# Attention scores in single-bank units: two alternating PSUM banks, twelve units per group instead of eight

**Trace summary.** The page is one execution under the profiler, slowest core; times in us unless marked ns, Lnnn a source line. Parts: engine busy times, 40 slices in busy tenths (PEclk is TensorE's granted clock), DMA queues, the critical chain, the costliest instruction groups (busy, mean ns, idle before and its releaser), DMA issues. The chain is left out here.

```text
span 1442.6 us, 29613 instructions
## 1 busy us (share of the span) xinstructions
PE 1137.3 (79%) x9888; PEld 635.6 (44%) x9937; DVE 893.2 (62%) x1843; ACT 754.8 (52%) x1212; POOL 410.6 (28%) x537
## 2 busy tenths in 40 slices
PE   3348788888888887888878741999999379997996
PEld 1224345344444443444434321444444167775774
DVE  4664465766657666576634344666666857774785
ACT  1526466465674665747635422343343057775784
POOL 4126302203122032121310202010011057665674
PEclk8568999999999999999979865999999679998998
DMA  4061430524405334153232122353353057765773
GB/s 153 29 175 39 111 104 13 180 74 106 139 19 161 103 83 132 49 154 110 67 101 71 60 103 80 118 205 126 124 201 119 31 192 242 238 196 181 233 245 119
DMA packets 84908, 179.88 MB, mean 125 GB/s; under 512 B 11505, under 2 KB 34289, under 8 KB 81780
## 3 DMA queue, kind: packets, MB, share of 16 engines
q1 hardware_dynamic: 66260, 117.84, 26.8%
q0 software_dynamic: 18592, 61.33, 13.5%
HBM read 110.57 MB, written 71.63 MB: 126 GB/s over the span
## 5 line engine op out<-in xcount | busy, mean ns | idle before, releaser
L847 DVE TENSOR_REDUCE mx<-ps_s 128x2 f32<-128x256 f32 (+3 forms) x256 | 209.8, 819 | 141.6 <-PE ps_s L1021 140.6
L649 ACT ACTIVATE pT<-ps_s,escale 128x1024 f32<-128x1024 f32 (+3 forms) x256 | 203.7, 796 | 173.7 <-PE ps_s L1052 172.7
L1019 PE MATMUL ps_s<-big 96*128 96x384 f16 (+3 forms) x512 | 138.5, 322 | 65.4 <-DVE mx L847 41.2
L1050 PE MATMUL ps_s<-big 101*128 101x256 f16 (+3 forms) x512 | 137.8, 321 | 41.4 <-DMA big<-mT 21.4
L1859 DVE COPY big<-f_ew 128x1024 int32 (+1 forms) x156 | 110.0, 706 | 35.4 <-PE f_ps L2008 19.4
L479 POOL TENSOR_TENSOR parts<-qk,parts 128x512 f16<-128x512 f32 x64 | 74.5, 1164 | 200.4 <-ACT parts L609 200.2
L2008 PE MATMUL f_ps<-f_xgT,big 128*128 128x128 f16 x1872 | 121.6, 223 | 6.0 <-ACT f_xgT L1560 6.0
L2020 PE MATMUL f_ps<-big,f_gp 128*128 128x512 f16 x468 | 115.2, 382 | 0.7 <-DVE f_gp L1865 0.7
L2008 PEld LDWEIGHTS f_ps<-f_xgT,big 128*128 128x128 f16 x1872 | 112.0, 100 | 6.5 <-issue 6.1
L1019 PEld LDWEIGHTS ps_s<-big 96*128 96x128 f16 x512 | 51.8, 102 | 139.4 <-DVE mx L847 74.5
L1466 POOL DMA_INDIRECT f_ring<-token_rows,f_from_i x72 | 86.2, 1198 | 88.7 <-DVE f_to_i L1849 45.7
(11 more groups left out here) (301 smaller groups left out, 2093.6 us busy)
## 6 DMA issues: line engine op xcount, KB each, us to landing
big<-qk_rows SPq DMA_DIRECT2D x96, 256.0 KB, 5.3
qk_rows<-parts SPq DMA_DIRECT2D x64, 256.0 KB, 5.6
token_rows<-f_ring SPq DMA_DIRECT2D x8, 1088.0 KB, 5.3
h_rows<-h SPq DMA_DIRECT2D x8, 1024.0 KB, 4.4
wstage<-h_rows SPq DMA_DIRECT2D x8, 1024.0 KB, 8.1
h_rows<-wstage SPq DMA_DIRECT2D x32, 256.0 KB, 4.3
token_rows<-x2p SPq DMA_DIRECT2D x32, 256.0 KB, 2.1
f_ring<-token_rows SPq DMA_DIRECT2D x8, 1024.0 KB, 6.9
```

Source lines behind the costliest of these rows:

```text
L649: nc.scalar.activation(pT[:, k % 2, 2 * q:2 * q + 2, 0:w], ps_s2[:, :, 0:w], ACT.Exp, scale=escale[:, 0:1]).then_inc(p_ready[0], 1)
L847: nc.vector.tensor_reduce(mx[:, g % 2, i, 2 * q:2 * q + 2], ps_s1[:, :, 0:(i + 1) * P], axis=AX, op=ALU.max).then_inc(s1_read[0], 1)
L1019: nc.tensor.matmul(ps_s1[:, e, 0:(i + 1) * P], QS[0:KPARTS, g, j, i * P:(i + 1) * P], KS[0:KPARTS, g, j, 0:(i + 1) * P], start=True, stop= ...
L1050: nc.tensor.matmul(ps_s2[:, e, 0:w], KS[0:KPARTS + MROWS, g, j, s * P:(s + 1) * P], QS[0:KPARTS + MROWS, g, j, s * P:N], start=True, stop= ...
```

**Old kernel.**

| what | before |
|---|---|
| median of 3 runs | 1441.4 us (1441.15 to 1443.45) |
| profiled execution: its own time / span of the trace | 1444.5 / 1442.6 us |
| busy over the span: PE, DVE, ACT, POOL | 79%, 62%, 52%, 28% |
| busy in 400 to 500 us: PE, DVE, ACT | 84.58, 66.46, 62.47 us |
| busy in 600 to 700 us: PE, DVE, ACT | 83.66, 64.30, 64.72 us |
| granted TensorE clock in the same two stretches | 0.98, 0.98 of full speed |

**Computes.**

```python
qkv = _bitlinear(x, w_qkv).reshape(B, N, 3, H, D)
q, k, v = (qkv[:, :, 0], qkv[:, :, 1], qkv[:, :, 2])
attn = jnp.einsum('bnhd,bmhd->bhnm', q, k) * SCALE
causal = jnp.tril(jnp.ones((N, N), dtype=bool))
attn = jnp.where(causal, attn, NEG)
attn = jax.nn.softmax(attn, axis=-1)
out = jnp.einsum('bhnm,bmhd->bnhd', attn, v).reshape(B, N, C)
return _bitlinear(out, w_proj)
```

**Modification.** A unit is now what fits one bank: two heads side by side where a row has at most 256 columns, one head where it has 384 or 512. Units take the two banks in turn, and the writer of unit u waits for the reader of unit u - 2. A group has twelve units in place of eight pairs, so the reduction and the exponential of a long pair are two instructions. The semaphore counts, and what waits on them, follow.

```diff
+        UNITS = 12
...
+        def units(k, q, long):
+            first = k // NT * UNITS + ((0, 4, 8, 10) if long == 0 else (0, 2, 4, 8))[k % NT]
+            if k % NT in (long, long + 1):
+                return [(first + 2 * q + e, [2 * q + e]) for e in range(2)]
+            return [(first + q, [2 * q, 2 * q + 1])]
...
@@ ScalarE, scores_at
-                until(act, s2_ready, b, 2 * k + q + 1)
-                nc.scalar.activation(pT[:, k % 2, 2 * q:2 * q + 2, 0:w], ps_s2[:, :, 0:w], ACT.Exp,
-                                     scale=escale[:, 0:1]).then_inc(p_ready[0], 1)
+                for u, heads in units(k, q, 0):
+                    until(act, s2_ready, b, u + 1)
+                    nc.scalar.activation(pT[:, k % 2, heads[0]:heads[-1] + 1, 0:w],
+                                         ps_s2[:, u % 2, 0:len(heads) * w].rearrange("p (e n) -> p e n", n=w), ACT.Exp,
+                                         scale=escale[:, 0:1]).then_inc(p_ready[0], 1)
@@ VectorE, maxima_at
-                until(dve, s1_ready, b, 8 * g + 2 * i + q + 1)
-                nc.vector.tensor_reduce(mx[:, g % 2, i, 2 * q:2 * q + 2], ps_s1[:, :, 0:(i + 1) * P], axis=AX,
-                                        op=ALU.max).then_inc(s1_read[0], 1)
+                w = (i + 1) * P
+                for u, heads in units(NT * g + i, q, 2):
+                    until(dve, s1_ready, b, u + 1)
+                    nc.vector.tensor_reduce(mx[:, g % 2, i, heads[0]:heads[-1] + 1],
+                                            ps_s1[:, u % 2, 0:len(heads) * w].rearrange("p (e n) -> p e n", n=w), axis=AX,
+                                            op=ALU.max).then_inc(s1_read[0], 1)
@@ TensorE, maxima_at
-                if not (at_start(b) and g == 0 and i == 0 and q == 0):
-                    until(pe, s1_read, b, 8 * g + 2 * i + q)
-                for e in range(2):
-                    j = 2 * q + e
-                    nc.tensor.matmul(ps_s1[:, e, 0:(i + 1) * P], QS[0:KPARTS, g, j, i * P:(i + 1) * P],
-                                     KS[0:KPARTS, g, j, 0:(i + 1) * P], start=True, stop=False)
-                    last = nc.tensor.matmul(ps_s1[:, e, i * P:(i + 1) * P], identb[:, :], maskb[:, 0, :],
-                                            start=False, stop=True)
-                last.then_inc(s1_ready[0], 1)
+                w = (i + 1) * P
+                for u, heads in units(NT * g + i, q, 2):
+                    if not at_start(b) or u >= 2:
+                        until(pe, s1_read, b, u - 1)
+                    for e, j in enumerate(heads):
+                        nc.tensor.matmul(ps_s1[:, u % 2, e * w:(e + 1) * w], QS[0:KPARTS, g, j, i * P:(i + 1) * P],
+                                         KS[0:KPARTS, g, j, 0:w], start=True, stop=False)
+                        last = nc.tensor.matmul(ps_s1[:, u % 2, e * w + i * P:(e + 1) * w], identb[:, :], maskb[:, 0, :],
+                                                start=False, stop=True)
+                    last.then_inc(s1_ready[0], 1)
@@ TensorE, scores
-                if not (at_start(b) and k + q == 0):
-                    until(pe, p_ready, b, 2 * k + q)
...
+                for u, heads in units(k, q, 0):
+                    if not at_start(b) or u >= 2:
+                        until(pe, p_ready, b, u - 1)
...
@@ TensorE, values
-                until(pe, p_ready, b, 2 * k + 2)
+                until(pe, p_ready, b, units(k, 1, 0)[-1][0] + 1)
```

More of the change, by code:

```diff
@@ L218, in attention_phase @@
         stacked = [signal("stacked0", 16 * 6, "sp"), signal("stacked1", 16 * 6, "sp")]
-        s1_ready = signal("s1_ready", 32, "pe")
-        s1_read = signal("s1_read", 32, "dve")
+        s1_ready = signal("s1_ready", G * UNITS, "pe")
+        s1_read = signal("s1_read", G * UNITS, "dve")
         mm_ready = signal("mm_ready", G, "pool")
@@ L224, in attention_phase @@
         m_stacked = signal("m_stacked", 16 * G * HG, "sp")
-        s2_ready = signal("s2_ready", 32, "pe")
-        p_ready = signal("p_ready", 32, "act")
+        s2_ready = signal("s2_ready", G * UNITS, "pe")
+        p_ready = signal("p_ready", G * UNITS, "act")
         pv_done = signal("pv_done", 16, "pe")
@@ L354, in load_ahead @@
                 if k == 0:
-                    until(sp, s2_ready, B - 1, 32)
+                    until(sp, s2_ready, B - 1, G * UNITS)
                     for dst, src in ahead_loads:
@@ L375, in stack @@
                 if not at_start(b):
-                    until(sp, s2_ready, b - 1, 16 * (half + 1))
+                    until(sp, s2_ready, b - 1, 2 * UNITS * (half + 1))
                 for st, w, order in ((QS, 0, (0, 0, 1)), (KS, 1, (0, 1, 0))):
@@ L492, in group_at @@
             def group_at(b, g, back):
-                until(pool, s1_read, b, 8 * g + 8)
+                until(pool, s1_read, b, UNITS * (g + 1))
                 m = mx[:, g % 2, :, :]
@@ L1045, in scores @@
                     until(pe, m_stacked, b, 16 * HG * (g + 1))
-                if not (at_start(b) and k + q == 0):
-                    until(pe, p_ready, b, 2 * k + q)
[L1048 to L1054, removed]
+                for u, heads in units(k, q, 0):
+                    if not at_start(b) or u >= 2:
+                        until(pe, p_ready, b, u - 1)
+                    for e, j in enumerate(heads):
+                        nc.tensor.matmul(ps_s2[:, u % 2, e * w:(e + 1) * w], KS[0:KPARTS + MROWS, g, j, s * P:(s + 1) * P],
+                                         QS[0:KPARTS + MROWS, g, j, s * P:N], start=True, stop=False)
+                        last = nc.tensor.matmul(ps_s2[:, u % 2, e * w:e * w + P], identb[:, :], maskb[:, 1, :],
+                                                start=False, stop=True)
+                    last.then_inc(s2_ready[0], 1)
             def values(b, k):
```

**Effect.** The kernel needs nearly the same time, 0.35% less.

The changed kernel took 1440.53 us, the median of 20 runs (1432.46 to 1447.54), beside 1445.87 us of 20 runs before (1441.15 to 1453.91): ratio 0.9965, 95% interval 0.9948 to 0.9982. It is 5.3 us faster, where 30 were forecast.

The account below looks back on a forecast made before the run. The prediction took TensorE's instruction stream to set the pace in the attention loop. From 1441.4 us it took off 45 us of waits and added back 15, near 1411 us, with a range of 1392 to 1433.

Parts of the forecast that it names:

- TensorE's stream of instructions sets the pace: Attention loop, 300 to 700 us: TensorE busy about 85 of every 100 us, its idle time ending in waits for other engines.
- Three quarters of the 60 us go, about 45 us: First and second score products: waits for the row maximum (41.2 us) and exponential (18.7 us) were to shrink by this much.
- the slack: Two banks in turn: about one reduction (686 ns) and one head's products in long steps, a whole half step in short ones.
- Of 45 us I give back about 15: Part of the freed time returns as longer transfer waits, 24.0 and 21.4 us today, on chains of fixed length.
- the stacked operands' chain before the third group: Transfer chain of fixed length, starting from TensorE's own progress, expected to span five half steps of 32.
- The price of the split: 128 more instructions each on VectorE and ScalarE, about 19 and 32 us of busy time, mostly in those engines' free time.
- the 51 us of busy time: Extra work over the loop from splitting long pairs: about 19 us for reductions and 32 us for exponentials.
- The way to 1450 us: Long steps: if ScalarE and VectorE are locally slower, some 20 us land on the path; slower by over 0.2%: chance 0.09.

Follow-up runs that it names:

- the split alone: Kernel before, two banks still one buffer, reduction and exponential of a long pair each made two instructions, one per head: ratio 1.0021, 1446.35 us beside 1441.16.
- the maxima half alone: Kernel before, with only the first score product and the reduction for the maxima on single-bank units in turn: ratio 0.9887, 1427.56 us.
- the scores half: Kernel before, with only the second score product and the exponential on single-bank units in turn: ratio 0.9958, 1442.25 us beside 1446.76.

**Why the gain was a sixth of the forecast.**

**The main cause.** The change took 25.9 us from TensorE's waits for VectorE and ScalarE (59.9 to 34.0 us), where the forecast took 45. These 19.1 us are most of the 25 us by which the gain fell short of 30. Of the 25.9 us, 9.2 came back as longer waits for two transfers; in five sequences in the middle of the loop it was 6.1 of 11.0. In these five TensorE was also busy 5.1 us longer for the same products, at a granted clock of 0.94 for 0.96, and they took 1.8 us longer than before; what the loop gained in this pair of traces, it gained in its first and its last sequence, 4.8 us in each. That freed time comes back at the transfers is shown: with the maximum cut to 32 columns 31.4 us of waits for VectorE vanished, 17.2 us came back at the two transfers and 6.5 us at the exponential, and with the m rows' transfers left out as well (the maxima on their way into the second product) the kernel was 80 us faster. The lower clock is measured, but what brings it about is not shown.

**"TensorE's stream of instructions sets the pace": right, but incomplete.** A chain that starts at TensorE's own instructions sets it too: from the transposes of the maxima to the second product that needs them in the operand are 5.29 us before, 5.27 after, and 5.28 with the maximum cut to 32 columns, while the wait at its end was 0.96, 1.27 and 1.93 us. For the stacked operands no such length was read.

**"Three quarters of the 60 us go, about 45 us": wrong, and the largest error.** 25.9 us went, 43%. In long steps a unit gains only one head's distance. Where the first head's unit was late by 0.55 us it is no longer late, but the second head's waits 0.74 us; before, both heads had one wait. And where the reader of the bank is held up by other work, a second unit helps little. The longest wait for VectorE in each of the middle sequences went from 1.40 to 1.00 us: between the reduction before it and the one that frees the bank, VectorE works for 2.6 us on other instructions without a pause, in both kernels. Before and after:

```profile
533.42 0.39 PE L1019 MATMUL ps_s<-big 96*128 96x512 f16 x1 [1.40 <-DVE mx L847]
```

```profile
527.12 0.39 PE L1036 MATMUL ps_s<-big 96*128 96x512 f16 x1 [1.00 <-DVE mx L862]
```

The longest wait for ScalarE, also once per sequence, went from 1.53 to 1.43 us. I had read the mean wait as if it lay inside the slack, without looking at which instruction waits next and what its reader does before.

**"Of 45 us I give back about 15": the mechanism right, one share for all of it wrong.** Against 25.9 us freed over the whole kernel, 9.2 us came back at the two transfers, 35% where 33% was forecast, and 0.8 us at the value products. But in the five middle sequences it was 6.1 of 11.0 us, 55%, and with the maximum cut to 32 columns 17.2 of 31.4, 55% over the whole kernel. That the whole change shows the forecast share is partly luck: in the first sequence the waits for VectorE fell by 7.7 us, and those for the transfers grew by only 2. The forecast also put the stacked operands' chain before the third group of a sequence; all eight of those waits stand before the first.

**The price of the split, "mostly in time that these engines have free": right, but not nothing.** With the split alone the kernel took 1446.35 us for 1441.16, ratio 1.0021 (0.9994 to 1.0048), and TensorE's waits for the exponential grew by 3.7 us. So at most some 7 of the 51 us of busy time landed on the path, where the sum had no term for it. The way to 1450 us, in which some 20 of them land there, did not come about.

**The clock had no term in the sum.** On one chip the mean granted clock of TensorE was 0.9014 before and 0.8966 with the whole change; with the maxima half alone, on another chip, 0.909 beside 0.9008. By straight lines through the 12 runs of the change and the 23 of before, read at clock 0.900, the two would be 1439.2 and 1448.4 us, 9.3 us apart; measured they are 3.4 apart. So an estimate of what the clock took is 6 us. This is a relation between runs, not an intervention. In the trace of the changed kernel, a place between two groups, by stretches (columns as above):

```profile
469.00:471.80 2.80, 1.21 (x12) 0.63 (x10) 2.70 (x12) 0.47 (x1) 0.00 (x0) 1.00 0.02 6
471.80:478.60 6.80, 6.01 (x33) 2.76 (x35) 1.26 (x3) 3.80 (x7) 0.00 (x0) 0.50 0.90 208
478.60:481.00 2.40, 2.40 (x19) 1.58 (x18) 1.41 (x3) 2.40 (x5) 0.00 (x0) 1.00 0.99 277
```

and TensorE's timeline at its beginning:

```profile
470.39 0.34 PE L1036 MATMUL ps_s<-big 96*128 96x384 f16 x1 [0.57 <-DVE mx L862]
...
472.37 0.61 PE L1067 MATMUL ps_s<-big 101*128 101x512 f16 x1 [1.59 <-DMA big<-mT]
```

Two waits of 0.57 and 1.59 us stand with one head's products between them, and then the clock is at half, 1.2 of 2.4 GHz, for 6.8 us; a product of 512 columns takes 0.61 us where it takes 0.39 at full clock. Before the change the same place has 0.55 us, two heads' products, and 1.33 us. In five sequences the changed kernel has four such stretches of 6.8 us there, the kernel before one of 3.4 us. With the maxima half alone the same place has 0.33 us, one head's products, and 1.56 us, and the clock fell behind it in one sequence of the five, for 3.4 us. In all, half clock takes up 41.0 us of the five sequences before, 54.6 us after, 61.4 us in a second trace of the changed kernel, and 27.3 us with the maxima half alone.

The Trainium skill, "TensorE: Matmul & The Clock Gate", section "Part 1: The HAM clock gate", says that half speed is the default and that recent activity lifts it. That agrees with the traces in so far as all eleven half-clock stretches of the changed kernel's five sequences begin during a wait for one of the two transfers or within 1 us after it, seven of the nine of before during such a wait or within 2 us after it, and as the kernel without the m rows' transfers stays at 1.00 in all five sequences. But many such waits are followed by no fall. Why both halves of the change keep or raise the clock, and the whole lowers it, stays open: an experiment that moves the second head's wait away from the transfer's and leaves all else was not made.

**The whole is less than its halves.** Beside before, the maxima half measured 0.9887 (0.9849 to 0.9926), the scores half 0.9958 (0.9936 to 0.9979), the whole 0.9965 and, again, 0.9985 (0.9961 to 1.0009). At one and the same clock it is not less, by an estimate from the same kind of straight lines. The maxima half took 1427.56 us at a mean clock of 0.909, where the line through the 13 runs of before on its chip, carried on a little beyond their highest clock of 0.906, gives 1434.7: 7 us. The scores half has 1445.9 beside 1448.4 us at 0.900: 2.5 us. Together that is 9.7 us, and the whole change has 9.3. So what the halves do not add up to is, by this estimate, the clock.

**What to carry to other kernels.**

Before counting a wait as gain, follow the waiting engine to its next wait on a chain of fixed length, and ask whether that chain began before the wait you remove; if so, the time comes back there. Splitting one buffer into two units gives the second unit a wait of its own; look at both, not at the mean. Look also at what the reader of the buffer does before it reads: a second buffer does not shorten that. And read the first and last turn of a loop apart from the middle, as the gain may lie in them alone. And where a loop of products has idle spots of a microsecond or two, compare the granted clock of both kernels over the same sequences before explaining a difference of half a per cent.

**What the runs showed of the hardware.**

The granted clock is part of the outcome at this scale. With the same 3335 products of five sequences in the records, TensorE was busy 387.59 us at clock 0.96, 392.73 at 0.94 and 395.62 at 0.93; with 3365 or 3366 of them, 369.48 at 1.00, 385.98 at 0.97 and 400.66 at 0.93 (the last with the split alone). Between runs of one kernel the time goes with it: straight lines through the runs of four kernels, 10 to 23 runs each, fall by 0.9 to 1.2 us for each 0.001 of mean clock. In the kernel with the maximum cut to 32 columns, the four small transfers per group, whose waits sum to 31.8 us, cost 80 us in all: their own waits, 25.6 us of waits for the stacked operands, which come by the same queue, and 27.8 us of TensorE's busy time, at a lower clock. What lets the stacked operands come earlier without them was not separated.
